# Mamba scan loop: one state product in four moves to VectorE, its scalings move to Pool and ScalarE, and the two z products are issued side by side

## Chip, core and metric

One NeuronCore of a Trainium2 chip runs the whole program. The metric is device time in microseconds (us) of one execution. TensorE, VectorE, ScalarE and Pool (GpSimd) are compute engines with a queue of their own each; SP issues DMAs. A profiled execution shows the granted TensorE clock beside the busy times.

## The reference, cut to what matters

The program computes an attention block, a small mixture of experts, four Mamba layers and a second mixture of experts. The change is in the four Mamba layers. For each of 4 sequences (batch rows) of 512 steps in the kernel's layout:

```python
xi, z = split(x @ in_w.T)
xc = silu(conv(xi) + cb)
dt, Bm, Cm = split(xc @ xp_w.T)            # 8, 16 and 16 columns
delta = softplus(dt @ dtw.T + dtb)
# scan over time, 256 channels x 16 states
h = exp(delta*A) * h + (delta*xc) * Bm      # per state s
y = sum_s(h[s] * Cm[s])
y = (y + xc*D) * silu(z)
x = y @ ow.T
```

## The kernel before, in words

The loop runs 16 **steps**: 4 layers (l) times 4 blocks of 512 columns (b). A step has UN = 32 **units** p = 0..31. Unit p belongs to state group k = p // 8 (four states each) and channel group g = p % 8 (32 channels); 4 states x 32 channels fill the 128 partitions. All data are fp32. Each unit takes these stages, one engine each:

- ScalarE, `decay` (L2192): exp(delta * A) of 128x512 into a ring of 8 (`dec`).
- Pool, ScalarE and VectorE, `scale_by_b` (L1869, L2170, L2301): delta*x in transposed form (`duT`, SBUF) times a column of B, into `scaled`, one of three buffers per state group. A group has 16 such scalings of 128x256. VectorE does four states at once for half of group 0 (all kk, j = 0..3 in one 128x1024 instruction), reading PSUM (`slot`) and the small SBUF tile `BT`.
- TensorE, `input_of` (L2003): four transposes of `scaled` into one of three PSUM banks `dbx`.
- VectorE, `scan` (L2310): the recurrence over 512 columns, from `dec` (SBUF) and `dbx` (PSUM) into `hs`, a ring of 8 in SBUF.
- Pool, `weigh` (L1880): for units p-1 and p together, `hs` (SBUF) times the spread rows of C, `Cc` (SBUF), 128x1024, into `hcm`, a ring of 12. This is called the **product** below.
- TensorE, `fold_quad` (L2019): sums four units over their states into `y_bank`.

Besides, each step prepares the next one: `xi` (L1934), `silu_xi` (L2116), `z` (L1947), `silu_z` (L2121), `x_proj`, `dt_proj`, `turn_du`, `copy_dut` (L2132) and others, written into fixed places of the order by unit number. After the last units of a block come `gate_y` (L2287) and `out_proj` (L1991). In the last step VectorE also adds the result to x in `gate_out`, whose second instruction (L2334, 128x512) reads both of its inputs from SBUF.

Every engine runs its own list in the order written; semaphores join them. VectorE's list in a step is 32 scans with, in between, `scale_by_b` after units 19, 20, 23 and 26 (not in the last step), `gate_y` after 7 and 8, `make_dt` after 9 and 10, `make_du` after 10 and 11. Pool's list is 16 products (after odd p), with scalings between some. TensorE issues z for h = 1 at unit 29, then the fold of a quad and the transposes of unit 30, and z for h = 0 after these. z for h = 1 waits until VectorE's scalings have read the PSUM slot; z for h = 0 waits for the first half of `silu_xi`, whose input lay in its slot. ScalarE's `silu_z` waits for both.

Of the kernel before, what the change touches and what calls it, by code (L numbers as in the profile page):

```python
# [11 lines left out]
P = 128  # L12
# [35 lines left out]
def build_stages(nc, A, out):  # L48
    keep = ExitStack()
    with keep:  # L50
# [1627 lines left out]
        with st5:  # L1678
# [42 lines left out]
            s_bx, s_dec, s_sc, s_hc, s_ys, s_fm = map(sem, ("dbx_in_psum", "decay_ready", "scan_done", "hc_ready", "y_started", "hcm_folded"))  # L1721
# [27 lines left out]
            hc_after = [p // 2 * 2 + 2 for p in range(UN)]  # L1749

            with nc.Block() as block:  # L1751
                @block.sync
                def _(sp):
# [30 lines left out]
                    def spread_c(l, n, k):  # L1784
                        turn(s_hc, at(l, n - 1, UN, 8 * k + 8))
                        spread_rows(Cc[:, k, :], n, 16 + 4 * k, s_cb[k])
# [68 lines left out]
                def _(pool):  # L1855
# [27 lines left out]
                    own_scales = {1: (2, (2, 3)), 3: (2, (4, 5)), 5: (2, (6, 7))}  # L1883

                    def step(l, b):
                        for p in range(1, UN, 2):
                            weigh(l, b, p)
                            if first(l, b) and p in (1, 3):
                                for x in range(4 * p - 4, 4 * p + 4):
                                    scale_by_b(l, b, 1, x)  # L1890
                            elif first(l, b) and p in (5, 7):
                                for x in range(2 * p - 10, 2 * p - 6):
                                    scale_by_b(l, b, 2, x)
                            elif p in own_scales and not first(l, b):
                                k, some = own_scales[p]
                                for x in some:
                                    scale_by_b(l, b, k, x)
                            if p >= 23 and more(l, b + 1):
                                k, some = (1, (p - 23, p - 22)) if p < 31 else (2, (0, 1))
                                for x in some:  # L1900
                                    scale_by_b(l, b + 1, k, x)
# [12 lines left out]
                def _(pe):  # L1914
                    mm = nc.tensor.matmul

                    def xi(l, n, h, taps, dst=x_slot):
                        if taps[0] == 0:
                            if h == 1:
                                if layer(l, n) == 0:  # L1920
                                    pe.wait_ge(s_wc, 16)
                                else:
                                    pe.wait_ge(s_win, 128 + 16 * layer(l, n))
                                if n >= 4:
                                    pe.wait_ge(s_out, at(l, n - 4, 1, 1))
                                else:
                                    wait(pe, s_out, at(l, n, 1, 1) - 4)
                                if dst is x_slot and not first(l, n):
                                    wait(pe, s_dtc, at(l, n - 1, 1, 2))
                            elif dst is x_slot:  # L1930
                                wait(pe, s_dut, at(l, n, 1, 0))
                                wait(pe, s_k[0], at(l, n, 16, -8))
# [5 lines left out]
                    def z(l, n, h):  # L1938
                        wait(pe, s_wz, layer(l, n) * 16)
                        pe.wait_ge(s_dut, at(l, n, 1, 1))  # L1940
                        if h == 1:
                            pe.wait_ge(s_k[0], at(l, n, 16, 16))
# [72 lines left out]
                    def fold_quad(l, b, k, h):  # L2015
                        p = 8 * k + 4 * h
                        pe.wait_ge(s_hc, at(l, b, UN, p + 4))
# [4 lines left out]
                    def step(l, b):  # L2022
                        n = b + 1
                        for v in range(UN):
# [6 lines left out]
                            if more(l, n):  # L2031
# [8 lines left out]
                                if v in (29, 30):  # L2040
                                    z(l, n, 30 - v)
# [68 lines left out]
                def _(act):  # L2110
# [18 lines left out]
                    def copy_dut(l, n):  # L2129
                        wait(act, s_k[2], at(l, n - 1, 16, 0))  # L2130
# [3 lines left out]
                    def copy_bt(l, n):  # L2134
                        wait(act, s_k[2], at(l, n - 1, 16, 0))
# [58 lines left out]
                    def step(l, b):  # L2194
# [3 lines left out]
                        for w in range(UN):  # L2198
# [14 lines left out]
                            if more(l, n):  # L2213
# [12 lines left out]
                                if w == 21:  # L2226
                                    copy_dut(l, n)
                                if w >= 28:
                                    scale_by_b(l, n, 1, w - 20)
                            if w == 18 and not first(l, b):  # L2230
# [9 lines left out]
                    own_scales = {5: (2, 8), 6: (2, 10), 11: (2, 12), 12: (2, 14), 13: (3, 0), 14: (3, 2), 16: (3, 4), 17: (3, 6), 19: (3, 8), 20: (3, 10), 22: (3, 12), 23: (3, 14)}  # L2240
# [27 lines left out]
                def _(dve):  # L2268
# [26 lines left out]
                    def scale_by_b(l, n, kk):  # L2295
                        if kk == 0:
                            wait(dve, s_bx, at(l, n - 1, UN, 16))
                            dve.wait_ge(s_bt, at(l, n, 1, 1))
                            dve.wait_ge(s_dut, at(l, n, 1, 1))
                        columns = 256 * (kk % 2)  # L2300
                        TT(scaled[:, buffer_of(l, n, 0), kk, :, :, :],  # L2301
                           slot[1 + kk // 2][:, columns:columns + 256].rearrange("p (g c) -> p g c", c=32).unsqueeze(2).broadcast_to([P, 8, 4, 32]),
                           BT[:, n % 2, kk, 0:4].unsqueeze(1).unsqueeze(3).broadcast_to([P, 8, 4, 32]), ALU.mult).then_inc(s_k[0], 4)

                    def scan(l, b, p):
# [3 lines left out]
                        wait(dve, s_hc, at(l, b, UN, hc_after[p - HR] if p >= HR else hc_after[p - HR + UN] - UN))  # L2309
# [99 lines left out]
```

## Time and profile before

| | |
|---|---|
| median of 3 runs | 1380.64 us |
| the runs | 1375.47, 1380.64, 1384.33 us |
| profiled execution, its own time | 1384.09 us |
| its span in the profile | 1382.3 us |
| busy over the span: PE / VectorE / ScalarE / Pool | 1181.1 / 1115.2 / 1041.9 / 950.4 us |
| loop: first scan of the first step | 603.12 us from the span's start |
| a steady step | 46.97 us |

Busy times are sums over instructions of one execution; idle time before an instruction is put down to what released it. The page's shares are averages over the whole program, so the loop is read from stretches of it.

### The profile page before, as it was taken

What the parts mean: (1) busy time and instruction counts of PE and PEld (TensorE: products, weight loads), DVE (VectorE), ACT (ScalarE), POOL (GpSimd) and SP (SyncE); (2) the same over time, 40 slices, a digit from 0 to 9 for tenths busy, and PEclk for the clock granted to TensorE, in tenths of its full rate; (3) what the DMA queues carried; (4) which work ended last, traced back from release to release, by engine and by line L of the source; (5) the groups of instructions that cost most, each with busy time, mean ns of one, the idle gap of its engine ahead of it and who ended that gap; (6) DMA issues with size and microseconds to landing.
All of it is one profiled execution on the core that took longest, in us unless ns stands there. A gap on an engine that the chain in (4) does not pass through costs nothing. (4 is left out here: it accounts for less than half of the span.)

```text
span 1382.3 us, 21804 instructions
## 1 busy us (share of the span) xinstructions
PE 1181.1 (85%) x6683; PEld 616.4 (45%) x6683; DVE 1115.2 (81%) x1571; ACT 1041.9 (75%) x1817; POOL 950.4 (69%) x856
## 2 busy tenths in 40 slices
PE   6377899999539999889899899989988999899775
PEld 3362244444435667534444444444444444444332
DVE  6866899999666223169999989999999999999996
ACT  3336999999352223379988998899889889988881
POOL 7661512111563533259999999999999999999985
PEclk9785999999759999999999999999999999999987
DMA  2032233342128014324424432452244244324410
GB/s 68 11 105 75 88 107 114 120 121 78 33 90 274 29 48 135 88 62 100 94 59 97 99 74 52 102 118 65 62 104 101 58 89 100 85 48 100 100 54 16
DMA packets 86062, 118.22 MB, mean 86 GB/s; under 512 B 16053, under 2 KB 47232, under 8 KB 85576
## 3 DMA queue, kind: packets, MB, share of 16 engines
q1 hardware_dynamic: 79688, 99.59, 27.9%
q0 software_dynamic: 6272, 17.38, 4.3%
q8 instruction: 49, 0.80, 0.2%
q14 instruction: 53, 0.43, 0.1%
HBM read 90.80 MB, written 26.92 MB: 85 GB/s over the span
## 5 line engine op out<-in xcount | busy, mean ns | idle before, releaser
L1880 POOL TENSOR_TENSOR hcm<-hs,Cc 128x1024 f32<-128x1024 f32 x256 | 601.8, 2373 | 53.3 <-issue 43.6
L2310 DVE TENSOR_TENSOR_SCAN hs<-decay,dbx 128x512 f32<-128x512 f32 x512 | 591.4, 1202 | 38.6 <-ACT decay L2192 21.5
L2192 ACT ACTIVATE decay<-dtr,a_cur 128x512 f32<-128x512 f32 x512 | 359.7, 718 | 11.0 <-DVE hs L2310 10.3
L2003 PEld LDWEIGHTS dbx<-ident_sb,scaled 128*128 128x128 f32 x2048 | 228.6, 142 | 312.3 <-DVE hs L2310 170.9
L2003 PE MATMUL dbx<-ident_sb,scaled 128*128 128x128 f32 x2048 | 309.8, 283 | 58.4 <-DVE hs L2310 56.9
L2170 ACT ACTIVATE scaled<-duT,BT 128x256 f32<-128x256 f32 x514 | 234.7, 503 | 0.1
L2019 PE MATMUL y_bank<-hcm,fold_sb 128*32 128x512 f32 x1024 | 140.7, 622 | 7.6 <-POOL hcm L1880 7.6
L920 ACT ACTIVATE ex<-tt 128x1024 f32<-128x1024 f32 x128 | 138.3, 1080 | 6.2 <-DVE tt L970 5.4
L1869 POOL TENSOR_SCALAR scaled<-duT,BT 128x256 f32<-128x256 f32 x270 | 127.0, 484 | 13.9 <-ACT duT L2132 13.9
L1934 PE MATMUL slots<-XT,w_tap 128*128 128x512 f32 (+1 forms) x240 | 121.5, 593 | 1.2 <-PEq L1310 1.2
L969 DVE TENSOR_TENSOR tt<-bank_l,gt 128x512 f32<-128x512 f32 x128 | 87.4, 683 | 21.4 <-PE bank_l L813 18.8
L914 ACT ACTIVATE gt<-bank_d,dgh 128x512 f32<-128x512 f32 x128 | 91.0, 712 | 1.1 <-PE bank_d L807 0.9
L970 DVE SCALAR_TENSOR_TENSOR tt<-bank_l,gt 128x512 f32<-128x512 f32 x128 | 87.0, 679 | 0.0
L2301 DVE TENSOR_TENSOR scaled<-slots,BT 128x1024 f32<-128x1024 f32 x60 | 72.3, 1205 | 12.7 <-ACT duT L2132 12.7
L853 PE MATMUL bank_pv<-ex,v_head 128*32 128x512 f32 x512 | 70.5, 625 | 0.5 <-DVE ybig L977 0.5
L742 POOL CAST weight_rows<-w_row 128x1 uint32 (+1 forms) x24 | 4.4, 185 | 82.6 <-PE bank_e L840 82.4
L1668 DVE TENSOR_TENSOR hid<-sil,u_bank 128x320 f32<-128x320 f32 x32 | 15.6, 487 | 52.0 <-ACT sil L1546 52.0
L1587 DVE TENSOR_TENSOR hid<-sil,u_bank 128x512 f32<-128x512 f32 x32 | 21.9, 687 | 43.8 <-ACT sil L1523 26.7
L2019 PEld LDWEIGHTS y_bank<-hcm,fold_sb 128*32 128x32 f32 x1024 | 20.4, 109 | 72.1 <-issue 52.1
L1415 POOL DMA_INDIRECT shares_of_tokens<-eo,to_u x18 | 17.2, 954 | 47.0 <-ACT eo L1567 43.4
L1523 ACT ACTIVATE sil<-g_bank 128x512 f32<-128x512 f32 x32 | 19.1, 597 | 39.7 <-PE u_bank L1441 39.7
L2121 ACT ACTIVATE zs<-slots 128x1024 f32<-128x1024 f32 x16 | 16.4, 1025 | 39.6 <-PE slots L1947 39.6
(342 smaller groups left out, 1919.6 us busy)
## 6 DMA issues: line engine op xcount, KB each, us to landing
dtr<-dt_turn SPq DMA_DIRECT2D x60, 512.0 KB, 8.4
Cc<-bc_turn SPq DMA_DIRECT2D x256, 64.0 KB, 2.1
dt_turn<-dt SPq DMA_DIRECT2D x15, 512.0 KB, 2.8
conv_row<-in_conv_row SPq DMA_DIRECT2D x4, 512.0 KB, 6.2
shares_of_tokens<-zeros SPq DMA_DIRECT2D x2, 1024.0 KB, 10.1
w_rg<-in_w_rg SPq DMA_DIRECT2D x8, 256.0 KB, 2.8
w_ru<-in_w_ru SPq DMA_DIRECT2D x8, 256.0 KB, 3.0
w_rd<-in_w_rd SPq DMA_DIRECT2D x8, 256.0 KB, 2.9
```

The lines of the kernel that those rows point to most:

```text
L914: nc.scalar.activation(gt[:, st % RING, :], bank_d[st % 2][:, :], ACT.Tanh, scale=dgh[:, i:i + 1]).then_inc(s_G, 1)
L920: nc.scalar.activation(ex[:, (st // 4) % 2, st % 4, :, :], tt[:, st % RING, :, :], ACT.Exp).then_inc(s_E, 1)
L969: nc.vector.tensor_tensor(tt[:, st % RING, 0, :], bank_l[st % 2][:, 0, :], gt[:, st % RING, :], ALU.add)
L970: nc.vector.scalar_tensor_tensor(tt[:, st % RING, 1, :], bank_l[st % 2][:, 1, :], -1.0, gt[:, st % RING, :], ALU.mult, ALU.subtract).then_ ...
L1869: nc.gpsimd.tensor_scalar(scaled[:, buffer_of(l, n, k), kk, :, j, :], duT[:, n % 2, kk, :].rearrange("p (g c) -> p g c", c=32), BT[:, n % ...
L1880: nc.gpsimd.tensor_tensor(hcm[:, r - 1:r + 1, :], hs[:, p % HR - 1:p % HR + 1, :], Cc[:, k:k + 1, :].broadcast_to([P, 2, 512]), ALU.mult). ...
L1934: last = mm(dst[h][:, d:512], w_tap[:, 3 - d, P * h:P * h + P], XT[:, n % 4, 0:512 - d], start=(d == 0), stop=(d == 3))
L2003: last = nc.tensor.transpose(dbx[bank_of[p]][:, P * kk:P * kk + P], scaled[:, buffer_of(l, b, k), kk, g, :, :].rearrange("p j c -> p (j c) ...
L2019: last = mm(y_bank[h][32 * q:32 * q + 32, :], fold[:, :], hcm[:, ring_of(l, b, p + q), :], start=False, stop=(k == 3), tile_position=(0, 3 ...
L2170: nc.scalar.activation(scaled[:, buffer_of(l, n, k), kk, :, j, :], duT[:, n % 2, kk, :].rearrange("p (g c) -> p g c", c=32), ACT.Copy, sca ...
L2192: nc.scalar.activation(dec[:, p % DR, :], dtr[:, b % 2, g, :], ACT.Exp, scale=a_cur[:, 4 * g + k:4 * g + k + 1]).then_inc(s_dec, 1)
L2310: nc.vector.tensor_tensor_scan(hs[:, p % HR, :], dec[:, p % DR, :], dbx[bank_of[p]][:, :], 0.0, ALU.mult, ALU.add).then_inc(s_sc, 1)
```

## The change

VectorE does no scalings any more. After units 4, 12, 20 and 28 it does the product of units 2-3, 10-11, 18-19 and 26-27 (`by_vector`), which Pool skips; the semaphore s_hv counts these. The scalings that VectorE did go to Pool and ScalarE: Pool now scales x = 0..7 and ScalarE x = 8..15 of every state group, at the units of the tables `own_scales` and `next_scales`. Both z products are issued at unit 29, h = 1 then h = 0, without the waits on the group-0 scalings. `copy_out` moves from ScalarE's unit 18 to 16. Waits that counted Pool's products count 24 of Pool and 8 of VectorE per step.

```diff
+            by_vector = lambda p: p % 8 in (2, 3)
+            pool_pairs = lambda p: 6 * (p // 8) + (2, 2, 2, 2, 4, 4, 6, 6)[p % 8]
...
                     def spread_c(l, n, k):
-                        turn(s_hc, at(l, n - 1, UN, 8 * k + 8))
+                        turn(s_hc, at(l, n - 1, 24, 6 * k + 6))
+                        turn(s_hv, at(l, n - 1, 8, 2 * k + 2))
...
-                    own_scales = {1: (2, (2, 3)), 3: (2, (4, 5)), 5: (2, (6, 7))}
+                    own_scales = {1: (2, (0, 1)), 3: (2, (2, 3, 4, 5)), 5: (2, (6, 7)), 7: (3, (0,)), 9: (3, (1,)), 11: (3, (2, 3, 4, 5)), 13: (3, (6,)), 15: (3, (7,))}
+                    next_scales = {21: (0, (0, 1, 2)), 23: (0, (3, 4, 5)), 25: (0, (6, 7)), 27: (1, (0, 1, 2, 3)), 29: (1, (4, 5)), 31: (1, (6, 7))}
 
                     def step(l, b):
                         for p in range(1, UN, 2):
-                            weigh(l, b, p)
+                            if not by_vector(p):
+                                weigh(l, b, p)
...
-                            elif p in own_scales and not first(l, b):
+                            elif p in own_scales:
                                 k, some = own_scales[p]
                                 for x in some:
                                     scale_by_b(l, b, k, x)
-                            if p >= 23 and more(l, b + 1):
-                                k, some = (1, (p - 23, p - 22)) if p < 31 else (2, (0, 1))
+                            if p in next_scales and more(l, b + 1):
+                                k, some = next_scales[p]
...
                             elif dst is x_slot:
                                 wait(pe, s_dut, at(l, n, 1, 0))
-                                wait(pe, s_k[0], at(l, n, 16, -8))
...
                         if h == 1:
-                            pe.wait_ge(s_k[0], at(l, n, 16, 16))
                             wait(pe, s_out, at(l, n, 1, -1))
...
-                        pe.wait_ge(s_hc, at(l, b, UN, p + 4))
+                        pe.wait_ge(s_hc, at(l, b, 24, 6 * k + (6 if h else 2)))
+                        if h == 0:
+                            pe.wait_ge(s_hv, at(l, b, 8, 2 * k + 2))
...
-                                if v in (29, 30):
-                                    z(l, n, 30 - v)
+                                if v == 29:
+                                    for h in (1, 0):
+                                        z(l, n, h)
...
-                        wait(act, s_k[2], at(l, n - 1, 16, 0))
+                        wait(act, s_k[3], at(l, n - 1, 16, 0))
...
+                                if 22 <= w < 26:
+                                    for x in (2 * w - 36, 2 * w - 35):
+                                        scale_by_b(l, n, 0, x)
...
-                            if w == 18 and not first(l, b):
+                            if w == 16 and not first(l, b):
                                 copy_out(l, b - 1)
...
-                    own_scales = {5: (2, 8), 6: (2, 10), 11: (2, 12), 12: (2, 14), 13: (3, 0), 14: (3, 2), 16: (3, 4), 17: (3, 6), 19: (3, 8), 20: (3, 10), 22: (3, 12), 23: (3, 14)}
+                    own_scales = {5: (2, 8), 6: (2, 10), 11: (2, 12), 12: (2, 14), 13: (3, 8), 14: (3, 10), 16: (3, 12), 17: (3, 14)}
...
+                    def weigh(l, b, p):
+                        k, g = units[p]
+                        dve.wait_ge(s_sc, at(l, b, UN, p + 1))
+                        wait(dve, s_fm, at(l, b, 8, p // 4 - 2))
+                        dve.wait_ge(s_cb[k], at(l, b, 64, 64))
+                        r = ring_of(l, b, p)
+                        TT(hcm[:, r - 1:r + 1, :], hs[:, p % HR - 1:p % HR + 1, :], Cc[:, k:k + 1, :].broadcast_to([P, 2, 512]), ALU.mult).then_inc(s_hv, 2)
...
                         for u in range(UN):
                             scan(l, b, u)
-                            if u in (19, 20, 23, 26) and more(l, n):
-                                scale_by_b(l, n, (19, 20, 23, 26).index(u))
+                            if u % 8 == 4:
+                                weigh(l, b, u - 1)
```

## Rows read from the trace of the kernel before

**Rows 1.** One steady step by engine: us, busy us (instructions), clock, DMA share, GB/s.

```profile
852.42:899.39 46.97, 42.95 (x255) 21.13 (x254) 44.32 (x42) 43.32 (x78) 44.65 (x33) 1.00 0.35 80
```

**Rows 2.** VectorE in order of time, same step: start, length, line, tiles, [idle before].

```profile
852.42 1.22 DVE L2310 TENSOR_TENSOR_SCAN hs<-decay,dbx 128x512 f32<-128x512 f32 x1 [0.27 <-ACT decay L2192]
854.37 1.22 DVE L2310 TENSOR_TENSOR_SCAN hs<-decay,dbx 128x512 f32<-128x512 f32 x1 [0.73 <-ACT decay L2192]
855.51 0.67 DVE L2287 TENSOR_TENSOR zs<-y_bank,zs 128x512 f32<-128x512 f32 x1
856.09 1.21 DVE L2310 TENSOR_TENSOR_SCAN hs<-decay,dbx 128x512 f32<-128x512 f32 x1
...
863.52 7.88 DVE L2310 TENSOR_TENSOR_SCAN hs<-decay,dbx 128x512 f32<-128x512 f32 x7
871.81 1.22 DVE L2310 TENSOR_TENSOR_SCAN hs<-decay,dbx 128x512 f32<-128x512 f32 x1 [0.41 <-ACT decay L2192]
873.89 1.23 DVE L2301 TENSOR_TENSOR scaled<-slots,BT 128x1024 f32<-128x1024 f32 x1 [0.85 <-ACT duT L2132]
...
895.68 3.44 DVE L2310 TENSOR_TENSOR_SCAN hs<-decay,dbx 128x512 f32<-128x512 f32 x3 [0.35 <-PE dbx L2003]
```

**Rows 3.** ScalarE in order of time, same step, around the two silus.

```profile
886.12 1.26 ACT L2116 ACTIVATE xc<-slots,pre_cols 128x512 f32<-128x512 f32 x2
890.18 1.02 ACT L2121 ACTIVATE zs<-slots 128x1024 f32<-128x1024 f32 x1 [2.79 <-PE slots L1947]
```

**Rows 4.** TensorE in order of time, same stretch (an fp32 product counts twice).

```profile
886.54 1.10 PE L1947 MATMUL slots<-XT,w_in 128*128 128x512 f32 x2 [0.52 <-DVE scaled L2301]
...
889.06 1.02 PE L1947 MATMUL slots<-XT,w_in 128*128 128x512 f32 x2
```

**Rows 5.** Pool in order of time, same step: seven products in a row, then an idle stretch.

```profile
860.02 16.37 POOL L1880 TENSOR_TENSOR hcm<-hs,Cc 128x1024 f32<-128x1024 f32 x7
878.61 4.70 POOL L1880 TENSOR_TENSOR hcm<-hs,Cc 128x1024 f32<-128x1024 f32 x2 [2.22 <-issue]
```

**Rows 6.** VectorE in order of time, last step: its four L2334, and scans 10 to 14.

```profile
1331.21 5.42 DVE L2334 TENSOR_TENSOR dtr<-dtr,GATE 128x512 f32<-128x512 f32 x1
1336.55 5.65 DVE L2310 TENSOR_TENSOR_SCAN hs<-decay,dbx 128x512 f32<-128x512 f32 x5
...
1342.82 1.45 DVE L2334 TENSOR_TENSOR dtr<-dtr,GATE 128x512 f32<-128x512 f32 x1
...
1362.30 2.90 DVE L2334 TENSOR_TENSOR dtr<-dtr,GATE 128x512 f32<-128x512 f32 x1
...
1378.89 0.69 DVE L2334 TENSOR_TENSOR dtr<-dtr,GATE 128x512 f32<-128x512 f32 x1
```

**Rows 7.** Pool in order of time, last step, beside the first three of these.

```profile
1330.49 0.93 POOL L1869 TENSOR_SCALAR scaled<-duT,BT 128x256 f32<-128x256 f32 x2
1331.39 4.69 POOL L1880 TENSOR_TENSOR hcm<-hs,Cc 128x1024 f32<-128x1024 f32 x2
1339.01 4.70 POOL L1880 TENSOR_TENSOR hcm<-hs,Cc 128x1024 f32<-128x1024 f32 x2 [2.93 <-DVE hs L2310]
...
1362.30 2.35 POOL L1880 TENSOR_TENSOR hcm<-hs,Cc 128x1024 f32<-128x1024 f32 x1
```

**Rows 8.** VectorE and Pool in order of time, an earlier stage; Pool whole and in part.

```profile
435.57 0.70 DVE L1637 TENSOR_TENSOR cand<-oh,row 128x128 f32<-128x128 f32 x1
...
433.96 2.88 POOL L1396 TENSOR_TENSOR w_tap<-w_in,conv_row 128x256 f32<-128x256 f32 x4 [6.39 <-DMA conv_row<-in_conv_row]
...
435.33 0.79 POOL L1396 TENSOR_TENSOR w_tap<-w_in,conv_row 128x256 f32<-128x256 f32 x1
```

**Rows 9.** VectorE and Pool in order of time, just before the first step.

```profile
591.62 4.62 DVE L2293 TENSOR_TENSOR GATE<-GATE,dtr 128x1024 f32<-128x1024 f32 x4
...
594.78 1.72 POOL L1869 TENSOR_SCALAR scaled<-duT,BT 128x256 f32<-128x256 f32 x1 [13.90 <-ACT duT L2132]
```

**Rows 10.** VectorE in order of time, first step: unit 7.

```profile
616.85 1.22 DVE L2310 TENSOR_TENSOR_SCAN hs<-decay,dbx 128x512 f32<-128x512 f32 x1 [2.59 <-PE dbx L2003]
```

More of the change, by code:

```diff
@@ L1720, in build_stages @@
             s_k = [sem(f"scaled_by_b{k}") for k in range(GROUPS)]
-            s_bx, s_dec, s_sc, s_hc, s_ys, s_fm = map(sem, ("dbx_in_psum", "decay_ready", "scan_done", "hc_ready", "y_started", "hcm_folded"))
+            s_bx, s_dec, s_sc, s_hc, s_hv, s_ys, s_fm = map(sem, ("dbx_in_psum", "decay_ready", "scan_done", "hc_ready", "hc_of_vector_ready", "y_started", "hcm_folded"))
             s_bst, s_dst, s_cb = sem("bc_stored"), sem("dt_stored"), [sem(f"c_spread{k}") for k in range(GROUPS)]
@@ L1748, in build_stages @@
             more = lambda l, n: not (l == 3 and n >= 4)
-            hc_after = [p // 2 * 2 + 2 for p in range(UN)]
+            by_vector = lambda p: p % 8 in (2, 3)
+            pool_pairs = lambda p: 6 * (p // 8) + (2, 2, 2, 2, 4, 4, 6, 6)[p % 8]
             with nc.Block() as block:
@@ L1893, in step @@
                                     scale_by_b(l, b, 2, x)
-                            elif p in own_scales and not first(l, b):
+                                if p == 7:
+                                    scale_by_b(l, b, 3, 0)
+                            elif p in own_scales:
                                 k, some = own_scales[p]
@@ L2134, in copy_bt @@
                     def copy_bt(l, n):
-                        wait(act, s_k[2], at(l, n - 1, 16, 0))
+                        wait(act, s_k[3], at(l, n - 1, 16, 0))
                         act.wait_ge(s_btp, at(l, n, 1, 1))
@@ L2293, in mix @@
                         TT(GATE[:, 8 * h:8 * h + 8, :], GATE[:, 8 * h:8 * h + 8, :], back[:, i, 8 * h:8 * h + 8, :], ALU.add).then_inc(s_fin, 1)
[L2295 to L2303, printed above, removed]
+                    def weigh(l, b, p):
[5 more added lines that the diff above has]
+                        TT(hcm[:, r - 1:r + 1, :], hs[:, p % HR - 1:p % HR + 1, :], Cc[:, k:k + 1, :].broadcast_to([P, 2, 512]), ALU.mult).then_inc(s_hv, 2)
                     def scan(l, b, p):
@@ L2308, in scan @@
                         dve.wait_ge(s_bx, at(l, b, UN, p + 1))
-                        wait(dve, s_hc, at(l, b, UN, hc_after[p - HR] if p >= HR else hc_after[p - HR + UN] - UN))
+                        if by_vector(p):
+                            wait(dve, s_hv, at(l, b, 8, 2 * (p // 8)))
+                        else:
+                            wait(dve, s_hc, at(l, b, 24, pool_pairs(p) - 6))
                         nc.vector.tensor_tensor_scan(hs[:, p % HR, :], dec[:, p % DR, :], dbx[bank_of[p]][:, :], 0.0, ALU.mult, ALU.add).then_inc(s_sc, 1)
```

## The prediction

> **What bounds the kernel now.** I read first the busy time of each engine over one steady step, from unit 6 to unit 6 of the next [rows 1]. The step lasts 46.97 us; Pool is busy 44.65, VectorE 44.32, ScalarE 43.32, TensorE 42.95, at full clock. Nobody has more than 4 us of room, so one total decides nothing; the waits do. VectorE's list in order of time shows its idle stretches: 0.27, 0.73, 0.41 and 0.85 us for ScalarE and 0.35 for TensorE, 2.6 us in all [rows 2]. ScalarE in turn stands 2.79 us before silu_z [rows 3], because z for h = 0 sits behind a fold and the transposes of unit 30 and starts at 889.06, though its input slot was free after the first half of silu_xi, about 886.7 [rows 3, 4]. Pool has one idle stretch, 2.22 us, where it has caught up with the scans [rows 5]. So VectorE's stream and ScalarE's z stall make the step; Pool follows with little to spare.
>
> **Prices.** A scan takes 1.115 us from start to start: (7.88 - 0.09)/7 [rows 2]. A product on Pool takes 2.34 (16.37/7, rows 5), a scaling on Pool 0.45 (two in 0.93, overlapping, rows 7). A small VectorE instruction takes 0.58 (855.51 to 856.09, rows 2). A 128x1024 product of two SBUF tiles on VectorE takes 1.13 when Pool reads nothing (4.62 for four, rows 9).
>
> **The change by sums.** VectorE drops four scalings of 1.12 to 1.23 us a step [rows 2] and gains four products of 1.13: no change, 32 x 1.115 + 4 x 1.13 + 6 x 0.58 = 43.7 us without idle time. Pool drops 4 products (-9.4) and gains 16 scalings (+7.2): 12 x 2.34 + 32 x 0.45 = 42.5. ScalarE has 32 scalings a step before and after. TensorE does the same work. z side by side lets z for h = 0 start at about 887.1, after the other z: ScalarE gains about 2 of its 2.79 us; and 0.85 (VectorE's wait for duT) goes with the scalings. In its place, z at unit 29 can hold the transposes of unit 30 until silu_xi is there; I cost that at 0 to 1 us before scan 30, hidden in the stall of VectorE that I find below at unit 28. copy_out two units earlier costs nothing, since its out_proj is long done by then. The new waits of the C loads and folds on s_hv are for products a scan or more behind: nothing. If that were all, the step would be about 45 us.
>
> **What the sum leaves out.** Pool's product reads hs and Cc, both in SBUF, and so does VectorE's new one. Before, VectorE's instructions in the loop take at least one tensor from PSUM, with one exception: L2334, in the last step. Alone it takes 0.69 us; beside Pool it takes 5.42, 1.45 and 2.90 [rows 6]. Each time it ends 0.55 us after Pool went idle or changed instruction: Pool ends at 1336.08, 1343.71 and 1364.65, VectorE at 1336.63, 1344.27 and 1365.20 [rows 6, 7]. Both do not run together. Nor does a one-input scaling of Pool run beside a two-input VectorE instruction: one took 1.72 instead of 0.47, ending 0.26 after VectorE's last [rows 9].
>
> How long VectorE must wait when Pool has more work queued is shown two ways. In an earlier stage it waits for one Pool instruction: it asks at 435.57, inside a product that runs 435.33 to 436.12, ends at 436.27, and Pool's chain goes on to 436.84 [rows 8]. In the loop it waited for two whole Pool products, asking at 1331.21 and getting nothing at the boundary at 1333.7 [rows 6, 7]. The first is the plainer rule, and behind VectorE's new product Pool has a scaling next, not another product; the second is this loop's own instruction. I take the first for the forecast, and the second for a rival. The Trainium skill, page "SBUF — State Buffer", section "Who interferes with whom", has a VectorE instruction with two SBUF inputs contend with a GpSimd instruction that reads SBUF, and whoever issues first keeps the pair for its whole instruction; it speaks against this change, and by it the time would be my forecast. The 5.42 us row is longer than that rule allows, since one product would have let VectorE go 2.3 us sooner; by that row the time would be the first rival's.
>
> **One step by stretches.** Pool's next product after each VectorE product needs the scan that follows it. So Pool starts at 1.33 us after VectorE's product (scan 1.115, tail 0.09 and 0.13 of signal, as the second scan from 1336.55 ends at 1338.87 and Pool starts at 1339.01 [rows 6, 7]), and VectorE asks again after 8 scans, 8.92 us.
> - Units 5-12: VectorE has six small instructions too and asks at 12.43. Pool has 3 products and 8 scalings, 10.6, plus what it lags (2.5, from the last stretch): done at 13.1, VectorE gets in between two scalings at about 12.8. Stretch 13.9.
> - Units 13-20: 3 products and 2 scalings, done at 9.25. Waits 0.3; stretch 10.4.
> - Units 21-28: products 21 (3.7), 3 scalings, 23 (7.4), 3 scalings, 25 from 8.7 to 11.05. VectorE asks at 8.92, just behind the start: waits 2.1. Stretch 12.1. Pool still has 6 scalings: lag 2.5.
> - Units 29-4: Pool reaches product 1 at about 9.0 and holds VectorE to 11.3: waits 2.4. Stretch 12.4, lag 2.5.
>
> Sum 48.8 us, against 46.97: +1.8 a step. ScalarE's and TensorE's gains vanish in these waits, as both may run ahead while VectorE stands. If VectorE asks just before product 1 starts, the step is 47.6.
>
> Over the run: 14 steady steps x 1.8 = 25. First step: the same waits, less most of the 2.59 us before unit 7 [rows 10], as Pool makes group 1's scalings earlier: +2. Last step: VectorE had no scalings there, so four products are added, 4.5, less idle time that they cover: +3. Together +30. From the profiled execution's own 1384.09 that is 1414; it lies 3.45 above the median of the runs, so I give 1411.
>
> **Rivals.**
> 1. *Pool does not let go.* VectorE waits until Pool runs dry, as at 1331.21. Units 5-12: Pool dry at 11.9, no wait, 13.6; 13-20: 10.4; 21-28: dry at 1.33 + 7.0 + 5.4 = 13.7, stretch 14.9; 29-4: 1.33 + 7.0 + 4.5 = 12.8, stretch 14.0. Step 52.7, +5.7; 14 x 5.7 = 80, first step +5, last +3: 1469. For it speaks the only case in the loop; against it the earlier stage.
> 2. *The gaps fall well.* VectorE asks before products 25 and 1 start and waits for one scaling (0.45) each time. Then Pool, never idle, is the bound: 42.5 + 4 x 0.9 (a VectorE product of 1.1 held, less 0.2 of Pool's own start hidden) = 46.1, -0.9 a step. 14 x -0.9 + 5 - 3.4 gives 1373. It needs VectorE to come 0.3 us sooner in units 21-28, a quarter of a scan.
> 3. *On the other side: no contention to speak of.* If the new product's inputs do not meet Pool's reads, the place that decides is ScalarE before silu_z: with 2 of its 2.79 us gone and 43.7 us of VectorE, the step falls to about 45, 14 x -2 = -28, and with +3 for the last step the time is 1356. It decides from the point where VectorE's waits in a step are under about 3 us in all (2.6 of idle and the 0.6 that restarts cost). Three of three cases in the loop are against it.
> 4. *Nothing comes of it:* waits of about 3 us eat the gain, 1380, taken with rival 2.
>
> **How the numbers follow.** Forecast 0.50 (1397 to 1428: 47.6 a step below, a scaling more at two waits above), rival 1 0.30 (1450 to 1485), rivals 2 and 4 0.13 (1367 to 1394), rival 3 0.07. Faster or slower counts from 1%, 13.8 us, about what runs that span 1375 to 1384 can tell. So faster 0.07, same 0.13, slower 0.80. The range runs from 1386 to 1476: it holds the forecast, most of rival 1 and the edge of rival 2.
>
> **What would show it.** In the profile of the changed kernel: VectorE's products at units 12 and 20 near 1.2 to 1.5 us and at 28 and 4 about 3.4 us each, ending 1.1 us after a Pool instruction ends (forecast), or 4 to 6 us, always ending 1.1 after Pool goes idle (rival 1), or 1.2 everywhere (rival 3). Pool's scalings after such a product are short in their own time but start late. ScalarE's 2.79 us before silu_z should be under 1. I am wrong if Pool reads stretch instead, or if TensorE, held by z at unit 29, delays scan 30 beyond the stall.

## The result, and the profile after

The changed kernel takes 1417.17 us (median of 9 runs, 1413.12 to 1421.53), the kernel before 1379.29 us beside it (10 runs, 1375.47 to 1384.33): ratio 1.0274, 95% interval 1.0253 to 1.0296. It is 38 us slower; the forecast was 1411.

The profiled execution of the changed kernel has an own time of 1418.95 us and a span of 1417.1 us, 34.8 us more than before. Counted from scan 0 of one step to scan 0 of the next, the loop's share is this: the first step went from 52.97 to 53.9 us, the fourteen steady steps from 47.15 to 49.19 on average (46.97 in most of them, [rows 1]), the last one, to the end of its last scan, from 51.29 to 54.7. That is 0.9 + 14 x 2.04 + 3.4 = 32.9 us; the rest, 1.9, lies before and behind the loop.

One steady step of the changed kernel, from scan 0 to scan 0, by engine (columns as in [rows 1]):

```profile
855.55:904.86 49.31, 44.49 (x253) 21.52 (x252) 48.62 (x43) 43.32 (x78) 44.62 (x45) 0.97 0.34 77
```

Against [rows 1], VectorE's busy time rises from 44.32 to 48.62 us, though its list of work is no longer than before. The other three engines have more room than they had. Where the 4.3 us are, one row of the page's groups says (count, busy us, mean ns):

```profile
L2311 DVE TENSOR_TENSOR hcm<-hs,Cc 128x1024 f32<-128x1024 f32 x64 | 137.8, 2154 | 0.0
```

The new product takes 2.15 us on average, where it takes 1.19 when nothing is in its way. VectorE in order of time, from just before this step to its end, shows which ones are long:

```profile
849.60 2.67 DVE L2311 TENSOR_TENSOR hcm<-hs,Cc 128x1024 f32<-128x1024 f32 x1
...
859.45 2.33 DVE L2321 TENSOR_TENSOR_SCAN hs<-decay,dbx 128x512 f32<-128x512 f32 x2 [0.35 <-PE dbx L2007]
861.70 3.71 DVE L2311 TENSOR_TENSOR hcm<-hs,Cc 128x1024 f32<-128x1024 f32 x1
...
877.82 1.37 DVE L2311 TENSOR_TENSOR hcm<-hs,Cc 128x1024 f32<-128x1024 f32 x1
...
888.02 1.49 DVE L2311 TENSOR_TENSOR hcm<-hs,Cc 128x1024 f32<-128x1024 f32 x1
...
895.25 3.81 DVE L2321 TENSOR_TENSOR_SCAN hs<-decay,dbx 128x512 f32<-128x512 f32 x3 [0.16 <-issue]
898.98 2.61 DVE L2311 TENSOR_TENSOR hcm<-hs,Cc 128x1024 f32<-128x1024 f32 x1
```

These are the products after units 28, 4, 12, 20 and 28. The idle stretches of [rows 2], 2.6 us in all, have shrunk to 0.35 and 0.16. They didn't turn into speed: the profile counts a blocked product as busy, so the waiting has moved into VectorE's busy time. Pool in the same stretch:

```profile
848.81 2.35 POOL L1882 TENSOR_TENSOR hcm<-hs,Cc 128x1024 f32<-128x1024 f32 x1
...
861.32 2.36 POOL L1882 TENSOR_TENSOR hcm<-hs,Cc 128x1024 f32<-128x1024 f32 x1
863.67 3.81 POOL L1871 TENSOR_SCALAR scaled<-duT,BT 128x256 f32<-128x256 f32 x6
...
880.46 2.37 POOL L1882 TENSOR_TENSOR hcm<-hs,Cc 128x1024 f32<-128x1024 f32 x1 [2.35 <-issue]
...
890.78 2.36 POOL L1882 TENSOR_TENSOR hcm<-hs,Cc 128x1024 f32<-128x1024 f32 x1 [2.35 <-issue]
...
898.16 2.35 POOL L1882 TENSOR_TENSOR hcm<-hs,Cc 128x1024 f32<-128x1024 f32 x1
```

The product at 849.60 asks inside Pool's product of 848.81. That one ends at 851.16, and VectorE's ends 1.11 us later, at 852.27. At 898.98 it is the same: Pool ends at 900.51, VectorE at 901.59. Pool's own instruction isn't stretched; it is the scaling behind it that waits (six scalings take 3.81 us here, where six at 0.45 are 2.7). At 861.70 something else shows: Pool's product ends at 863.68, and VectorE ends 1.73 us later, not 1.08. It let one more scaling of 0.45 pass before it got in.

TensorE's granted clock, 1.00 in [rows 1], is 0.97 in this step. It stands at 0.50, the lower of its two levels (1.2 GHz), for 3.4 us from 868.72. Just before, TensorE had stood 2.77 us for the scan behind the long product:

```profile
867.79 0.63 PE L2007 MATMUL dbx<-ident_sb,scaled 128*128 128x128 f32 x4 [2.77 <-DVE hs L2321]
```

Thirteen of the fourteen steady steps have such a stretch; before the change, only the last has. In eleven of them it lies about units 7 to 9, and VectorE's idle time in the step stays at 0.5 to 0.7 us, so it costs little. In two it lies at units 14 to 17: VectorE then idles 1.9 us, and these steps take 49.72 and 49.74.

ScalarE and TensorE around the silus (to be read against [rows 3, 4]):

```profile
900.48 1.02 ACT L2128 ACTIVATE zs<-slots 128x1024 f32<-128x1024 f32 x1 [0.76 <-PE slots L1951]
...
908.21 0.59 ACT L2134 ACTIVATE dbc<-slots 40x512 f32<-40x512 f32 x1 [3.26 <-PE slots L1959]
```

```profile
898.02 1.02 PE L1951 MATMUL slots<-XT,w_in 128*128 128x512 f32 x2
899.28 1.10 PE L1951 MATMUL slots<-XT,w_in 128*128 128x512 f32 x2 [0.24 <-ACT xc L2123]
...
904.47 1.05 PE L1959 MATMUL slots<-xc,w_xp 128*40 128x512 f32 x2
...
907.04 1.05 PE L1959 MATMUL slots<-xc,w_xp 128*40 128x512 f32 x2
```

silu_z now waits 0.76 us instead of 2.79. The next thing that ScalarE needs from TensorE, the copy of dbc, waits 3.26 instead of this row of the kernel before:

```profile
895.12 0.59 ACT L2127 ACTIVATE dbc<-slots 40x512 f32<-40x512 f32 x1 [0.47 <-PE slots L1955]
```

The last step answers to [rows 6, 7]. VectorE's three L2345 beside Pool (L2334 before) took 3.17, 1.32 and 2.40 us:

```profile
1364.97 3.17 DVE L2345 TENSOR_TENSOR dtr<-dtr,GATE 128x512 f32<-128x512 f32 x1
...
1375.46 1.32 DVE L2345 TENSOR_TENSOR dtr<-dtr,GATE 128x512 f32<-128x512 f32 x1
...
1397.31 2.40 DVE L2345 TENSOR_TENSOR dtr<-dtr,GATE 128x512 f32<-128x512 f32 x1
```

```profile
1364.76 0.47 POOL L1871 TENSOR_SCALAR scaled<-duT,BT 128x256 f32<-128x256 f32 x1
1365.20 2.34 POOL L1882 TENSOR_TENSOR hcm<-hs,Cc 128x1024 f32<-128x1024 f32 x1
```

The first of them asked at 1364.97 inside a scaling that ended at 1365.23, got nothing there, and ended 0.60 us after the product that followed.

### The profile page after: what moved, and what is told of

Same layout as the page of the kernel before. It is cut to its first block and busy times, and to the rows that moved or that the text cites. A ratio compares the mean times of both kernels' runs of the same rounds, so it can differ in the third digit from the quotient of the medians.

```text
span 1417.1 us, 22142 instructions
## 1 busy us (share of the span) xinstructions
PE 1202.4 (85%) x6683; PEld 623.5 (44%) x6683; DVE 1176.5 (83%) x1575; ACT 1040.0 (73%) x1809; POOL 954.3 (67%) x1040
## 5 line engine op out<-in xcount | busy, mean ns | idle before, releaser
L1882 POOL TENSOR_TENSOR hcm<-hs,Cc 128x1024 f32<-128x1024 f32 x192 | 453.9, 2365 | 82.3 <-issue 64.8
L2007 PE MATMUL dbx<-ident_sb,scaled 128*128 128x128 f32 x2048 | 323.2, 290 | 82.8 <-DVE hs L2321 81.6
L2007 PEld LDWEIGHTS dbx<-ident_sb,scaled 128*128 128x128 f32 x2048 | 235.0, 146 | 343.9 <-issue 183.7
L2199 ACT ACTIVATE decay<-dtr,a_cur 128x512 f32<-128x512 f32 x512 | 354.6, 712 | 11.9 <-DVE hs L2321 11.6
L1871 POOL TENSOR_SCALAR scaled<-duT,BT 128x256 f32<-128x256 f32 x518 | 280.9, 557 | 13.9 <-ACT duT L2139 13.9
L2177 ACT ACTIVATE scaled<-duT,BT 128x256 f32<-128x256 f32 x506 | 229.5, 498 | 0.1
L2311 DVE TENSOR_TENSOR hcm<-hs,Cc 128x1024 f32<-128x1024 f32 x64 | 137.8, 2154 | 0.0
L1668 DVE TENSOR_TENSOR hid<-sil,u_bank 128x320 f32<-128x320 f32 x32 | 15.6, 487 | 52.0 <-ACT sil L1546 52.0
L2016 PE MATMUL y_bank<-xc,eo 128*32 128x512 f32 x256 | 44.9, 782 | 0.1
```

What stands on the lines that cost most here:

```text
L1871: nc.gpsimd.tensor_scalar(scaled[:, buffer_of(l, n, k), kk, :, j, :], duT[:, n % 2, kk, :].rearrange("p (g c) -> p g c", c=32), BT[:, n % ...
L1882: nc.gpsimd.tensor_tensor(hcm[:, r - 1:r + 1, :], hs[:, p % HR - 1:p % HR + 1, :], Cc[:, k:k + 1, :].broadcast_to([P, 2, 512]), ALU.mult). ...
L2007: last = nc.tensor.transpose(dbx[bank_of[p]][:, P * kk:P * kk + P], scaled[:, buffer_of(l, b, k), kk, g, :, :].rearrange("p j c -> p (j c) ...
L2177: nc.scalar.activation(scaled[:, buffer_of(l, n, k), kk, :, j, :], duT[:, n % 2, kk, :].rearrange("p (g c) -> p g c", c=32), ACT.Copy, sca ...
L2199: nc.scalar.activation(dec[:, p % DR, :], dtr[:, b % 2, g, :], ACT.Exp, scale=a_cur[:, 4 * g + k:4 * g + k + 1]).then_inc(s_dec, 1)
L2311: TT(hcm[:, r - 1:r + 1, :], hs[:, p % HR - 1:p % HR + 1, :], Cc[:, k:k + 1, :].broadcast_to([P, 2, 512]), ALU.mult).then_inc(s_hv, 2)
```

## The experiments

The theory is the prediction's: VectorE's new product and Pool's reads exclude one another, and the waits that this makes at units 28 and 4 set the step. The rivals are that something else in the change does it: z at unit 29 holding TensorE, or more work in VectorE's stream; and that the waits only show who is late anyway, so that taking them away moves them elsewhere.

**1. The contention taken away.** VectorE's product becomes a copy of hs through a reduction over an axis of length one. It has the same shape, place and semaphores, but one SBUF input, and leaves C out.

```diff
-    TT(hcm[...], hs[...], Cc[:, k:k + 1, :].broadcast_to([P, 2, 512]), ALU.mult).then_inc(s_hv, 2)
+    nc.vector.tensor_reduce(hcm[...], hs[...].unsqueeze(3), AX.X, ALU.add).then_inc(s_hv, 2)
```

> The changed kernel, but VectorE's product reads one SBUF tensor instead of two: a reduction over an axis of length 1 copies hs to hcm, so the product with C is left out for these units. Same length, same place, same waits, same semaphores. Theory A (two SBUF inputs meet Pool's reads): each of these instructions takes 1.2 us everywhere, the 3.6 to 4.8 us of waiting per step are gone, a steady step falls from 49.2 to about 45 and the time to 1355 to 1365. Theory B (the new order does it: scalings moved onto Pool, z that holds TensorE, more waits on semaphores): the instruction is short but the step stays near 49, the time within 1% of 1417.

Measured: 1370.35 us, ratio to before 0.9943 (0.9918 to 0.9968), 46.8 us less than the changed kernel, but above the 1355 to 1365 of Theory A. The group of the new products in its trace (shortest, median and longest ns; first and last start):

```profile
L2311 DVE TENSOR_REDUCE hcm<-hs x64: 1185/1194/1197, 606.0 to 1345.2; 128x1024 f32<-128x1024 f32 x64
```

All 64 take 1.19 us, though Pool is at its products beside them: same place, same length, one input fewer. The reduction is another operation as well, but that isn't it. The kernel before has a TENSOR_TENSOR of this shape that reads one tensor from PSUM and one from SBUF, L2301. At 873.89 it took 1.23 us [rows 2] inside Pool's run of products [rows 5], and none of its 60 took more, 45 of them wholly beside Pool's products. So the second SBUF input makes the waiting. The 64 took 76.4 us instead of 137.8, 61.4 less; of that the run gained only 46.8. VectorE and TensorE around unit 29 show what took the rest:

```profile
925.23 1.19 DVE L2311 TENSOR_REDUCE hcm<-hs 128x1024 f32<-128x1024 f32 x1
926.34 1.21 DVE L2321 TENSOR_TENSOR_SCAN hs<-decay,dbx 128x512 f32<-128x512 f32 x1
928.89 5.81 DVE L2321 TENSOR_TENSOR_SCAN hs<-decay,dbx 128x512 f32<-128x512 f32 x5 [1.34 <-issue]
```

```profile
924.27 1.02 PE L1951 MATMUL slots<-XT,w_in 128*128 128x512 f32 x2
926.11 1.10 PE L1951 MATMUL slots<-XT,w_in 128*128 128x512 f32 x2 [0.81 <-ACT xc L2123]
927.14 1.07 PE L2025 MATMUL y_bank<-hcm,fold_sb 128*32 128x512 f32 x8
928.13 1.53 PE L2007 MATMUL dbx<-ident_sb,scaled 128*128 128x128 f32 x12
```

The second z waits 0.81 us for silu_xi, and the fold and the transposes of unit 30 stand behind it on TensorE. VectorE idles 1.34 us before scan 30.

**2. z side by side alone.** The kernel before, with only this edit.

```diff
-    if v in (29, 30):
-        z(l, n, 30 - v)
+    if v == 29:
+        for h in (1, 0):
+            z(l, n, h)
```

> The kernel before with one part of the change: both z products at unit 29, h = 1 first, its wait on VectorE's scalings kept. If ScalarE's 2.79 us before silu_z set the step, as the prediction read it, about 2 of them go, VectorE's 1.4 us of waiting for decay go too, and a step falls by 1 to 1.5 us: 1358 to 1366. If Pool, with 44.65 us of work a step, sets it instead, the gain is under 0.5 us a step and the time stays within 7 us of 1379.

Measured: 1386.04 us, ratio 1.0047 (1.0027 to 1.0067); the steady step grows from 47.15 to 47.78 us. Neither reading expected a longer step. ScalarE in its trace:

```profile
892.80 1.02 ACT L2122 ACTIVATE zs<-slots 128x1024 f32<-128x1024 f32 x1 [1.20 <-PE slots L1947]
...
899.97 0.59 ACT L2128 ACTIVATE dbc<-slots 40x512 f32<-40x512 f32 x1 [2.70 <-PE slots L1955]
```

1.59 us are gained before silu_z and 2.23 lost before the copy of dbc. TensorE's x_proj comes behind the transposes of unit 31 and of the next step's first units, and those wait for scans; that ScalarE comes sooner does not bring it forward. VectorE waits for decay as before; its one new idle stretch is before scan 30, whose transposes now come behind both z products:

```profile
894.38 5.81 DVE L2311 TENSOR_TENSOR_SCAN hs<-decay,dbx 128x512 f32<-128x512 f32 x5 [0.54 <-issue]
```

**3. Another order on Pool.** In the changed kernel the scalings between products 21, 23, 25 and 29, 31, 1 move behind them.

```diff
-    next_scales = {21: (0, (0, 1, 2)), 23: (0, (3, 4, 5)), 25: (0, (6, 7)), 27: (1, (0, 1, 2, 3)), 29: (1, (4, 5)), 31: (1, (6, 7))}
+    next_scales = {25: (0, (0, 1, 2, 3, 4, 5, 6, 7)), 27: (1, (0, 1, 2, 3))}
```

(own_scales takes the rest: group 1's x = 4 to 7 after product 1, and so on.)

> The changed kernel with the same work on every engine, only Pool's list reordered: after products 21, 23, 25 and after 29, 31, 1 no scalings stand between, they come behind. VectorE asks at unit 28 when Pool is among scalings, and at unit 4 inside product 31 with product 1 next. Theory A, VectorE served at the next boundary between Pool's instructions: waits of at most 0.5 us at unit 28 and about 0.3 at unit 4, a step of 46.3 to 47, time 1379 to 1390. Theory A, but a product followed by another does not let VectorE in (as in the last step of the kernel before): wait of 2.6 us at unit 4, step about 48, time 1400 to 1410. Theory B: the lists do the same work, no change, 1410 to 1420.

Measured: 1393.06 us, ratio 1.0092 (1.0065 to 1.0118), 24 us less than the changed kernel and outside all three expected ranges. VectorE's products after units 4, 12, 20 and 28 in one step:

```profile
996.04 2.24 DVE L2309 TENSOR_TENSOR hcm<-hs,Cc 128x1024 f32<-128x1024 f32 x1
...
1010.69 1.22 DVE L2309 TENSOR_TENSOR hcm<-hs,Cc 128x1024 f32<-128x1024 f32 x1
...
1020.74 2.70 DVE L2309 TENSOR_TENSOR hcm<-hs,Cc 128x1024 f32<-128x1024 f32 x1
...
1032.90 1.26 DVE L2309 TENSOR_TENSOR hcm<-hs,Cc 128x1024 f32<-128x1024 f32 x1
```

In this step the wait at unit 28 went from 1.46, the mean of the changed kernel, to 0.07 us (against 1.19), that at unit 4 fell, and unit 20, where none was expected, got one of 1.51. So the order of Pool's list, with the same work, is worth 24 us: the waits follow from where Pool stands when VectorE asks. The run was also to show what happens where one Pool product follows another directly; VectorE never asked at such a place, and that stays open.

**4. Half of the change.** VectorE takes the products at units 12 and 20 only and keeps two of its four scalings (kk 0 and 1).

```diff
-    by_vector = lambda p: p % 8 in (2, 3)
+    by_vector = lambda p: p in (10, 11, 18, 19)
...
+    if u == 21 and more(l, n):
+        for kk in range(2):
+            scale_by_vector(l, n, kk)
```

(A wait in front of xi at unit 24, for scan 22, keeps its slot until these scalings have read it.)

> A version of the changed kernel that keeps VectorE out of Pool's way: VectorE does only the products at units 12 and 20, which cost 1.2 to 1.5 us in the changed kernel, and takes back two of its four scalings from PSUM (after unit 21); Pool does 14 products and 24 scalings, 43.6 us; ScalarE is unchanged, z stays side by side. Theory A: VectorE 43.7 us plus under 0.8 of waiting, step about 45 to 45.5, time 1352 to 1362, below both kernels. Theory B (the new order costs): above 1395.

Measured: 1436.29 us, ratio 1.0423 (1.0376 to 1.0469). It is above 1395, as Theory B had it, but it says little of the change, because my added wait holds TensorE; total us, times and longest, over most of the loop:

```profile
PE slots L1940 <- DVE hs L2333: 35.2, 14, 2.7
```

That is 2.5 us a step. The products took 1.2 to 2.2 us.

**5 and 6. z apart again, with the contention and without.** The changed kernel, and the one of experiment 1, each with z at units 29 and 30 as before (the edit of experiment 2 turned round).

> The changed kernel with one part undone: z for h = 1 at unit 29 and z for h = 0 at unit 30, behind the fold and the transposes, as before the change. Theory A, as the prediction has it: VectorE's waits for Pool hide what z does on TensorE and ScalarE either way, so a step stays within 0.3 us of 49.2 and the time within 5 us of 1417. The other reading: the z hold on TensorE is part of the loss, and 1 us a step or more comes back: 1395 to 1403.

> As e1 (VectorE's product copies hs and leaves C out, one SBUF input), with z apart as in e5. With the waits for Pool gone, e1 showed 1.32 us of VectorE before scan 30 in a step, where TensorE stands at z for the silu. If that hold is a cost of the change that the waits had hidden, it goes here, and a step falls from 46.7 to 45.5 to 46, 1354 to 1362. If ScalarE's later silu_z takes its place (2.79 us as before the change), the time stays at 1370 or rises to 1378.

Measured: 1417.44 us, ratio 1.0256 (1.0217 to 1.0295), and 1354.74 us, ratio 0.9814 (0.9762 to 0.9866). The four kernels make a square:

| | z side by side | z apart |
|---|---|---|
| product of two SBUF inputs | 1417.17 | 1417.44 |
| one SBUF input (C left out) | 1370.35 | 1354.74 |

With the contention, z's place is worth nothing that these runs can tell, as was expected with VectorE standing at units 28 and 4 meanwhile. Without it, z side by side costs 15.6 us; the steady step is 46.74 against 45.34. With z apart the contention is worth 63 us; in the two profiled executions, which are 69.2 us apart, the products take 148.7 and 76.3 us, 72.3 apart. So nearly all of what the products lengthen shows in the time. A step of the sixth kernel:

```profile
834.57:879.79 45.22, 42.67 (x253) 21.10 (x252) 44.28 (x43) 43.15 (x78) 42.72 (x45) 1.00 0.36 84
```

VectorE is busy for 44.28 of 45.22 us.

The fifth kernel holds something else. In its profiled execution (1426.85 us, the longest of four) the products at unit 4 take 4.02 us on average, and two take 5.8. VectorE and Pool around one of these:

```profile
1158.44 5.81 DVE L2310 TENSOR_TENSOR hcm<-hs,Cc 128x1024 f32<-128x1024 f32 x1
```

```profile
1158.08 2.36 POOL L1882 TENSOR_TENSOR hcm<-hs,Cc 128x1024 f32<-128x1024 f32 x1
1160.41 2.76 POOL L1871 TENSOR_SCALAR scaled<-duT,BT 128x256 f32<-128x256 f32 x6
1165.51 2.36 POOL L1882 TENSOR_TENSOR hcm<-hs,Cc 128x1024 f32<-128x1024 f32 x1 [2.34 <-issue]
```

Pool finishes the product and all six scalings at 1163.17, and VectorE ends 1.08 us later, at 1164.25: it got in only when Pool ran dry. That is rival 1's mechanism.

**7. TensorE's chain.** The kernel before with z side by side, x_proj of both halves at unit 0, and the fold of units 20 to 23 a unit later. No product moves.

```diff
-    if v - late in (1, 2):
-        x_proj(l, n, v - late - 1)
+    if not first(l, b) and v == 0:
+        for h in range(2):
+            x_proj(l, n, h)
...
-    if v == 29:
+    if v == 30:
         fold_quad(l, b, 2, 1)
```

> The kernel before with z side by side (as e2), and two more moves on TensorE that e2's trace asks for: the fold of the quad at unit 29 goes behind the transposes of unit 30, and both x_proj go to unit 0 of the step, behind silu_z. No VectorE product, no scalings moved. If the chain scan, transposes, x_proj, dbc copy, decay is what gave e2's gain back (ScalarE stood 2.70 us before the dbc copy there), ScalarE's stalls fall from 4.2 us a step to about 1.5, a step from 46.97 to 45.3 to 45.8, and the time to 1354 to 1363. If Pool's stream sets the step, 1375 to 1380.

Measured: 1367.35 us, ratio 0.9892 (0.9861 to 0.9924), a few us more than expected. The copy of dbc waits no more; what ScalarE waits for now is silu_z, and behind it the transposes of B:

```profile
884.53 1.02 ACT L2125 ACTIVATE zs<-slots 128x1024 f32<-128x1024 f32 x1 [1.20 <-PE slots L1947]
...
888.91 0.57 ACT L2131 ACTIVATE dbc<-slots 40x512 f32<-40x512 f32 x1
...
895.52 0.22 ACT L2141 ACTIVATE BT<-slots 128x64 f32<-128x64 f32 x1 [1.19 <-PE slots L1962]
```

It beats both kernels without any product on VectorE.

**8. Half of the change with that chain.** Experiment 4 without my wait (kk 2 and 3 instead) and with TensorE's moves of experiment 7. z for h = 1 waits for group 0's scalings again.

> As e4 (VectorE does the products at units 12 and 20 alone, and two of its four scalings), but VectorE scales the half of group 0 that lies in the other PSUM slot, so that TensorE's convolution at unit 24 no longer waits for a scan (2.5 us a step in e4), with e7's moves on TensorE. Theory A: waits for Pool of under 1 us a step, step 45.0 to 45.6, time 1350 to 1360, at or below e7. If a two-input product on VectorE costs more than it takes off Pool even where it waits little, above e7 by 5 us or more.

Measured: 1415.50 us, ratio 1.0266 (1.0227 to 1.0305). That is 55 us above Theory A's range. The products at unit 12 took 2.28 us in most steps, up to 3.97. ScalarE also has a long new wait for the transposes of du (total us over most of the loop, times, longest):

```profile
ACT duT L2143 <- PE slots L1984: 35.0, 14, 4.3
```

TensorE's clock plays in as well: the ten steady steps with a stretch at 0.50 take 49.1 to 50.7 us, the four without 48.3. How its loss divides between these is not settled. Half of the products did not cost half here, with the order round them changed too.

**9 and 10. Each half freed.** Experiment 1's edit at units 28 and 4 only, and at units 12 and 20 only.

```diff
+    if k in (0, 3):          # tenth kernel: (1, 2)
+        nc.vector.tensor_reduce(...)
+    else:
         TT(hcm[...], hs[...], Cc[...], ALU.mult).then_inc(s_hv, 2)
```

> The changed kernel, with VectorE's products at units 28 and 4 (the two long ones) reading one SBUF input; those at units 12 and 20 are as in the change. Half of the new products so leave C out. Theory A, each stretch pays its own wait: the step is that of the kernel in which all four are freed, 46.8 us, and the waits left at units 12 and 20, about 0.6 us: 47.4, time 1380 (1374 to 1386). Theory B, the waits go with Pool's lag and move to the stretches that still ask: the products at units 12 and 20 grow from 1.2 to 1.9 to 2.3 to 3, the step is 48.5 or more, time 1395 or more.

> The other half: VectorE's products at units 12 and 20 read one SBUF input, those at units 28 and 4 are as in the change. Half of the new products so leave C out. Theory A: the step of the change, 49.3, less about 0.6: 48.7, time 1407 (1402 to 1412). Theory B: the products at units 28 and 4 take up what is saved, as VectorE comes sooner and Pool is still at work: each longer by 0.3 or more, time 1413 to 1420.

Measured: 1384.45 us, ratio 1.0034 (1.0007 to 1.0061), and 1409.54 us, ratio 1.0197 (1.0131 to 1.0262). The products that still read C, in the ninth and in the tenth kernel (ns shortest, median, longest):

```profile
L2314 DVE TENSOR_TENSOR hcm<-hs,Cc x32: 1197/1369/3673, 621.5 to 1342.2; 128x1024 f32<-128x1024 f32 x32
```

```profile
L2314 DVE TENSOR_TENSOR hcm<-hs,Cc x32: 1199/2586/3705, 610.9 to 1382.4; 128x1024 f32<-128x1024 f32 x32
```

In the steady steps the products left at units 12 and 20 took 1.32 and 1.38 us on average (1.38 and 1.44 in the changed kernel), those left at 28 and 4 took 2.44 and 3.18 (2.65 and 3.35). Nothing moved to the stretches that still ask: Theory A's ranges on both. Freeing units 28 and 4 gives back 33 us, units 12 and 20 about 8, and all four 47.

The ninth kernel is in its range by another way than Theory A's. A steady step of it at full clock and the next one:

```profile
838.90:885.58 46.68, 42.96 (x253) 21.05 (x252) 44.70 (x44) 43.15 (x79) 43.86 (x45) 1.00 0.36 81
885.58:933.61 48.03, 44.58 (x253) 22.13 (x252) 44.93 (x43) 43.24 (x79) 43.36 (x45) 0.96 0.37 91
```

At full clock the step is that of the first experiment, 46.67 us: the 0.3 us that VectorE waits at unit 20 only takes up idle time before later scans. Five of the fourteen steady steps have a stretch at 0.50 about units 14 to 18, VectorE idles 0.8 us or more before scan 19 for the transposes, and these steps take 47.9 to 48.4. In the profiled executions (1376.85 and 1370.25 us) that is most of what the ninth kernel loses on the first; why the clock falls there, and in none of the first's fourteen, is open. In the tenth kernel it lies at units 6 to 10 in most steps; those with a product of 3.07 at unit 4 are as long as the ones at full clock, 48.2.

**11 and 12. A faster kernel, and z once more.** Experiment 7 with the transposes of B at unit 5 instead of 6; and experiment 7 with z apart.

```diff
-    if v == (8 if late else 6):
+    if v == (8 if late else 5):
         turn_b(l, n)
```

> The kernel before with z side by side, x_proj at unit 0 and the fold at unit 30 (1367.35 us), and in addition the transposes of B a unit earlier on TensorE, at 5. ScalarE waited 1.19 us a step for them. Theory A, ScalarE's list sets the step there: the wait goes and the step falls from 46.05 to about 45.3, time 1356 (1351 to 1361). Theory B, Pool does (it is busy for about 45.5 us of a step): the step stays at 45.9 or more, time 1364 to 1369.

> The kernel before with x_proj at unit 0 and the fold at unit 30, and z at units 29 and 30 as before: the kernel of 1367.35 us without the z products side by side. Theory A, it is x_proj's place that counts and z side by side holds TensorE here as it did in the change without contention (1.45 us a step): 1350 to 1360. Theory B, both are needed, because silu_z then waits 2.79 us again: 1375 to 1382.

Measured: 1358.55 us, ratio 0.9841 (0.9808 to 0.9874), the best time here of a kernel that leaves nothing out; and 1364.14 us, ratio 0.9877 (0.9845 to 0.9909). A step of the eleventh kernel, and ScalarE's copy of B in it:

```profile
833.38:879.18 45.80, 42.55 (x253) 21.39 (x252) 44.09 (x43) 43.44 (x78) 44.67 (x33) 1.00 0.35 83
```

```profile
886.27 0.23 ACT L2141 ACTIVATE BT<-slots 128x64 f32<-128x64 f32 x1 [0.46 <-PE slots L1962]
```

The wait for B fell from 1.19 to 0.46, and the step from 46.10 to 45.81: the time lies where Theory A put it, the step between the two theories, with Pool's idle time down to 1.1 us. In the twelfth kernel neither theory held: silu_z waits 1.68 us there, not 2.79, and the interval of its ratio overlaps that of experiment 7. Once x_proj stands at unit 0, z side by side brings nothing that these runs can tell.

## Why the prediction was right, and where its steps missed

**The decision was right, and shown.** The prediction rested on VectorE's product and Pool's reads not running together. Experiment 1 removes the second SBUF input and takes the loss away. The Trainium skill, page "SBUF — State Buffer", section "Who interferes with whom", puts the line at two SBUF inputs on VectorE against a GpSimd instruction that reads SBUF, and says that one input, outside VectorE's 2-port modes, does not contend; the runs agree on both sides (2.15 us on average with two, 1.19 with one).

**The stretches came out close.** Forecast were 13.9, 10.4, 12.1 and 12.4 us for the stretches that end at units 12, 20, 28 and 4; measured, on average over the steady steps, 13.82, 10.48, 12.11 and 12.78. The step was to grow by 1.8 and grew by 2.04 us.

**When VectorE asks was wrong, and at unit 4 luckily so.** At units 28 and 4 it is the end of Pool's product that agrees, 11.01 and 11.41 us after VectorE's product before, where I had 11.05 and 11.3. VectorE asked at 9.45 and 9.43, not at 8.92, because its scans stood half a microsecond for their inputs, which the sum put at nothing. So the product at unit 28 took 2.65 us on average, not 3.4. At unit 4 the error helped: by my own figures VectorE asked at 8.92, just ahead of product 1 at 9.0, which is the branch of 47.6 us a step. What put it 0.38 us behind the start of that product (9.05) is the idle time left out, 0.35 of it before scan 3.

**The stretch that was too small is the one to unit 4.** I let VectorE in at the first end of a Pool instruction. At unit 28 that holds: all 15 such products beside Pool ended 1.08 to 1.13 us after Pool's product. At unit 4, of the 15 from the second step on, seven did; two came 0.19 us later, and six 0.64 to 1.08 later, because one or two of Pool's scalings went first, as at 861.70. Their mean in the steady steps is 3.35 us, where those let in at the first end took 3.06, and that 0.29 is most of the 0.38 by which this stretch is longer than its 12.4. Fourteen steady steps gave 28.6 us where I had 25, and the first step 0.9 where I had 2: its product at unit 4 met only scalings and took 1.37 us. The last step gave 3.4 where I had 3, by luck: its four products took 7.67 us, not 4.5, with one of 4.08 at unit 4, and its four L2345 took 2.9 us less than the L2334 before; the sum had neither.

**Rival 1** (VectorE waits until Pool runs dry, 1469 us; its four stretches as printed add up to 52.9, not 52.7, which makes 1472) is not what the changed kernel does: none of its 64 products waited through a whole further Pool product, and none at unit 28 or 4 of the steady steps until Pool ran dry. But the mechanism exists, as [rows 6] said: in the fifth kernel two products waited through six scalings each, and in the changed kernel's last step one instruction lost a boundary to a product, at 1365.23. I read it as the rare end of what made unit 4 longer; that is not shown.

**z at unit 29** was costed at 0 to 1 us, hidden in the stall at unit 28. Hidden it is (1417.17 against 1417.44), but its size was wrong: uncovered it costs 1.40 us a step (46.74 less 45.34). That is why rival 3's sum, 1356 us without contention, is missed by experiment 1 (1370). The kernel with z apart meets it (1354.74, 45.34 us a step), but not by rival 3's route, which was z side by side.

**ScalarE's 2.79 us** before silu_z I named as what makes the step beside VectorE's stream, with a gain of about 2 us. That step failed in its mechanism. The wait did fall below 1 us, as foretold, but the time came back before the copy of dbc (3.26 us), and in the kernel before the same edit alone makes the step longer by 0.63 us. What shortens the step is the place of x_proj and the fold in TensorE's order (experiments 7 and 12, which move both together), not z's. In the prediction the error cost nothing, since all of that gain was taken to vanish in the waits; rival 3 is 14 us off experiment 1 by it.

**Left open:** why the grant passes a waiting VectorE by at some boundaries and not at others (at unit 4 often, at unit 28 never), what happens between two Pool products in a row, how the loss of experiment 8 divides, and what makes TensorE's clock fall in one of these kernels and not in another.

## What to carry to other kernels

Before work moves from Pool to VectorE, count the SBUF inputs of the moved instruction: with two, its price here was not its own length but at least the rest of whatever Pool was reading, and VectorE pays it in order, with every scan behind it waiting. Such waits don't show as idle time; look for instructions of one form whose durations differ, and put their ends beside the other engine's. Look at TensorE's granted clock too: here it fell behind most of the long waits. And where an engine waits, ask what the next item from the same source waits for: shortening one of two waits on one chain only moves it.

## What the hardware showed that was not expected

A VectorE instruction that waits for Pool can lose several boundaries in a row: 4.15 us at 811.81, with two 0.45 us scalings ahead of it, and 3.17 us at 1364.97, where a scaling and a whole product went first. The Trainium skill, page "SBUF — State Buffer", section "Who interferes with whom", has whoever issues first keep the pair for its whole instruction; by that alone a wait ends with the Pool instruction that it met, which here it did in all cases at unit 28 and not in six of 15 at unit 4. Pool is held as well: the scaling that met VectorE's turn ended about 0.3 us after VectorE did. None of Pool's products in the changed kernel took more than 2.4 us, as what Pool had next at such a turn was a scaling. Two products of the fifth kernel lost every boundary until Pool had nothing left (5.81 us the longer).
